# Moving half of one matmul term to VectorE in an eight-core gated convolution kernel

**Profile.** The page is one execution under the profiler, slowest core; times in us unless marked ns, Lnnn a source line. Parts: engine busy times, 40 slices in busy tenths (PEclk is TensorE's granted clock), DMA queues, the critical chain, the costliest instruction groups (busy, mean ns, idle before and its releaser), DMA issues.

```text
span 140.8 us, 3843 instructions; the slowest of 8 cores (139.0 to 140.8 us)
## 1 busy us (share of the span) xinstructions
PE 121.8 (87%) x1430; PEld 64.8 (46%) x1430; DVE 112.9 (80%) x229; ACT 79.8 (57%) x148; POOL 96.7 (69%) x174
## 2 busy tenths in 40 slices
PE   0139999999996998999999999999999995997930
PEld 0129998565443344444444444444444432544400
DVE  0769999879917999998999899999997956277870
ACT  5342349262526749747856685576746636094770
POOL 7760679995989989996799599859985953200030
PEclk9999999999999999999999999999999999999996
DMA  4898998998989038958973977579638945003006
GB/s 139 178 286 275 216 213 174 212 222 187 212 193 210 1 80 208 222 128 181 222 174 85 217 170 165 126 169 218 138 81 199 205 102 194 5 0 149 0 22 276
DMA packets 12130, 22.71 MB, mean 161 GB/s; under 512 B 2256, under 2 KB 4560, under 8 KB 12112
## 3 DMA queue, kind: packets, MB, share of 16 engines
q1 hardware_dynamic: 12112, 22.47, 65.7%
HBM read 2.96 MB, written 2.10 MB: 36 GB/s over the span
## 4 chain that ended last, share of the span: by engine, by line
PE 67%; POOL 11%; ACT 5%; issue 5%; DMA 5%; DVE 3%; SPq 1%; POOLq 0%; DVEq 0%; ACTq 0%
PE zps L985 36%; PE zps L944 9%; PE wps L1077 8%; DMA xin<-x_in 5%; PE wps L1066 5%; PE hps L1011 2%; POOL gate L442 2%; POOL hl L417 1%; PE sps L1044 1%; ACT slope L588 1%; PE zps L1077 1%; PE hps L1054 1%; ACT xin L633 1%; POOL small L397 1%; ACT junk L579 1%
## 5 line engine op out<-in xcount | busy, mean ns | idle before, releaser
L985 PE MATMUL zps<-rep,whi 128*32 128x512 f16 (+1 forms) x768 | 64.6, 384 | 1.9 <-issue 1.9
L985 PE MATMUL zps<-rep,wlo 128*32 128x512 f16 (+1 forms) x384 | 38.0, 383 | 0.0
L985 PEld LDWEIGHTS zps<-rep,whi 128*32 128x32 f16 (+1 forms) x768 | 20.7, 96 | 28.4 <-issue 9.5
L588 ACT ACTIVATE slope<-zps,slope_b,par 128x1024 f32<-128x1024 f32 (+1 forms) x17 | 19.3, 1144 | 11.9 <-PE zps L985 11.9
L844 DVE SCALAR_TENSOR_TENSOR pre<-zps,bias,slope 128x1024 f32<-128x1024 f32 (+1 forms) x17 | 20.7, 1218 | 4.5 <-ACT slope L588 4.5
L442 POOL TENSOR_TENSOR gate<-gx,colp 128x1024 f32<-128x1024 f32 x8 | 19.8, 2471 | 6.4 <-DVE pre L893 6.1
L417 POOL TENSOR_TENSOR hl<-gx,hl 128x1024 f16<-128x1024 f32 x7 | 14.5, 2068 | 0.7 <-ACT hl L553 0.2
L1077 PE MATMUL wps<-wsum,v_blk 128*128 128x512 f32 x28 | 13.8, 615 | 0.0
L985 PEld LDWEIGHTS zps<-rep,wlo 128*32 128x32 f16 (+1 forms) x384 | 10.3, 96 | 7.4
L579 ACT ACTIVATE junk<-gate,small 128x1024 bf16<-128x1024 f32 x8 | 9.2, 1146 | 7.1 <-POOL small L447 7.1
L866 DVE SCALAR_TENSOR_TENSOR gate<-thw,gate 128x1024 f32<-128x1024 f32 x8 | 12.5, 1558 | 0.9 <-POOL gate L442 0.9
(11 more groups left out here) (165 smaller groups left out, 219.7 us busy)
## 6 DMA issues: line engine op xcount, KB each, us to landing
rep<-hl SPq DMA_DIRECT2D x64, 136.0 KB, 3.1
rep<-hl SPq DMA_DIRECT2D x32, 131.8 KB, 2.9
rep<-hl SPq DMA_DIRECT2D x32, 127.5 KB, 3.1
xin<-x_in SPq DMA_DIRECT2D x3, 512.0 KB, 7.9
out<-xin SPq DMA_DIRECT2D x3, 512.0 KB, 3.1
xin<-x_in SPq DMA_DIRECT2D x2, 256.0 KB, 3.2
w_cat<-cat_in SPq DMA_DIRECT2D x1, 512.0 KB, 9.7
out<-xin SPq DMA_DIRECT2D x2, 256.0 KB, 3.0
```

The costliest lines, as they stand in the source:

```text
L588: a.activation(slope[k][:, at], zps[k][:, at], ACT.Identity, bias=col("slope_b", la, k), scale=vec[f"a_b{k + 1}"][la]).then_inc(sem(f"slop ...
L985: ins = t.matmul(zps[k][g * CG:(g + 1) * CG, half * HALF:(half + 1) * HALF], w[0:used, la, k, d, :], rows, start=(d == 0 and p == 0), stop ...
```

**Timings so far.**

| what | before |
|---|---|
| time, median of 3 runs | 142.96 us (142.66 to 143.28) |
| profiled execution: its time; span of the slowest core | 142.56 us; 140.8 us |
| busy: TensorE, VectorE, ScalarE, GpSimd | 121.8, 112.9, 79.8, 96.7 us |
| busy from 72 to 86 us: TensorE, VectorE, GpSimd | 13.99, 13.35, 11.86 of 14 us |
| busy from 114 to 128 us: TensorE, VectorE, GpSimd | 12.05, 7.97, 2.95 of 14 us |
| variance plus epsilon in two columns, VectorE L826 | 0.46 us |
| granted TensorE clock in both stretches | 1.00 |

**Computes.**

```python
gx = x.reshape(b * 32, 32, h, w)
hw = einsum(w_hw, concat(mean(gx, 3), mean(gx, 2))) + b_hw
gate = gx * sigmoid(x_h) * sigmoid(x_w)
x1 = (gate - mean(gate)) * rsqrt(var(gate) + EPS) * gn_w + gn_b
br1 = prelu(conv3x3(gx, w_b1)) + gx
br2 = prelu(conv3x3(gx, w_b2, dilation=2)) + gx
x2 = einsum(w_cat, concat(br1, br2)) + b_cat
x11, x21 = softmax(mean(x1)), softmax(mean(x2))
weights = einsum(x11, x2) + einsum(x21, x1)
out = gx * sigmoid(weights)
```

**Modification.** Half of the gx term (pixels 0 to 511) is no longer made by three float16 matmuls for blocks 0 to 6: VectorE adds gx times `v12_base` to `pre[0]` behind the first prelu, and it passes through `weights` with the rest. The first float32 matmul of that half then starts the bank. The last block keeps both halves on TensorE. The first branch's matmuls read 96 partitions (the fourth block of its weights is zero) in all blocks, not only in the first two, and no longer wait for the shift-3 copies. GpSimd takes the mean of the gate one place sooner than the next iteration's `gate_columns`. ScalarE takes `gates(2)` and `exponent(0)` ahead of the rest. The variance plus epsilon is written once and read as a broadcast.

```diff
@@ deviation, variance (layer 1; layer 0 alike)
-                g.tensor_tensor(sm("rs", n, 2), sm("veps", n, 2), nums[:, 0:2], ALU.pow).then_inc(sem("rs"), 1)
+                g.tensor_tensor(sm("rs", n, 2), sm("veps", n).broadcast_to([P, 2]), nums[:, 0:2], ALU.pow).then_inc(sem("rs"), 1)
-                v.tensor_scalar(sm("veps", n, 2), sm("var", n).broadcast_to([P, 2]), 0.0, 4 * EPS, ALU.max,
+                v.tensor_scalar(sm("veps", n), sm("var", n), 0.0, 4 * EPS, ALU.max,
                                 ALU.add).then_inc(sem("veps"), 1)
@@ GpSimd's order
-                      [(gate_mean, 0), (gate_columns, 1), (deviation, 2), (half_scale, 2), (normalise, 2), (low, 2),
+                      [(gate_columns, 1), (deviation, 2), (half_scale, 2), (normalise, 2), (low, 2), (gate_mean, 1),
                        (gate_rstd, 0), (totals, 1)],
-                      [(gate_mean, 0), (gate_rstd, 0), (final, -1)])
+                      [(gate_rstd, 0), (final, -1)])
@@ ScalarE's prologue
-                       (square_x, 3), (slope1, 0), (slope2, 0), (square_gate, 0)],
+                       (square_x, 3), (slope1, 0), (slope2, 0), (square_gate, 0), (gates, 2), (exponent, 0)],
@@ setup_bases
+                dve.wait_ge(sem("bases"), 1)
+                then(v.reciprocal(single["v12_base"][:], base))
+                then(v.tensor_tensor(single["v12_base"][:], single["v12_base"][:], single["v12"][:], ALU.mult))
@@ sum_second
                 need(dve, "pre1", n)
+                if n.n < LAST:
+                    need(dve, "pre_gx", n)
@@ new
+            def sum_gx(n):
+
+                need(dve, "pre1", n)
+                need(dve, "gx", n)
+                at = slice(0, HALF)
+                v.scalar_tensor_tensor(pre[0][:, at], gx[n.n % 4][:, at], col("v12_base", n.layer), pre[0][:, at], ALU.mult,
+                                       ALU.add).then_inc(sem("pre_gx"), 1)
@@ VectorE's order
-                       (setup_bases, 0), (variance, 3), (gate_rows, 1), (prelu2, 0), (setup_low_blocks, 0)],
+                       (setup_bases, 0), (sum_gx, 0), (variance, 3), (gate_rows, 1), (prelu2, 0), (setup_low_blocks, 0)],
                       [(prelu2, -1), (branch_sums, -1), (sum_second, -1), (logits, -1),
-                       (row_sums, 2), (variance, 2), (softmax, -1), (sum_gate, -1), (prelu1, 0),
+                       (row_sums, 2), (variance, 2), (softmax, -1), (sum_gate, -1), (prelu1, 0), (sum_gx, 0),
@@ conv_part
-                    if k == 1 or n.n > 1:
+                    if k == 1:
                         need_last_block(pe, n)
-                used = P - CG if n.n < 2 and k == 0 else P
+                used = P - CG if k == 0 else P
@@ weights_gx, weights
-                for half in range(2):
+                for half in range(0 if n.n == LAST else 1, 2):
-                        ins = t.matmul(weights_bank(n)[:, at], v_blk[:, n.layer], sum_of(n)[:, at], start=False, stop=True)
+                        ins = t.matmul(weights_bank(n)[:, at], v_blk[:, n.layer], sum_of(n)[:, at],
+                                       start=(at.start == 0 and n.n < LAST), stop=True)
```

More of the change, by code:

```diff
@@ L168, in build @@
                                "least_v", "size_v", "small_v", "v_base", "vs_base", "vs_base_r", "whole_v",
-                               "per_share", "half_tanh")}
+                               "per_share", "half_tanh", "v12_base")}
         def col(name, la, k=None):
@@ L814, in variance @@
                 if n.layer == 0:
-                    v.tensor_scalar(sm("veps", n, 2), hps[:, VAR].broadcast_to([P, 2]), EPS / GX ** 2, None,
+                    v.tensor_scalar(sm("veps", n), hps[:, VAR], EPS / GX ** 2, None,
                                     ALU.add).then_inc(sem("veps"), 1)
```

**Forecast.** The prediction took VectorE to become the pace in the middle, with gains only at the two ends: +0.7 (middle) - 0.6 (start) - 1.6 (end) = -1.5 us, giving 141.4 us, range 140.2 to 142.9.

**Outcome.** New time over old: 1.0182, so slower.

The changed kernel takes 145.57 us (median of three executions) against 142.96 us: the ratio is 1.0182, 95% interval 1.0146 to 1.0218, slower by 1.8%. The forecast was 141.4 us. The profiled execution took 145.57 us, with a span of 143.8 us on core 2.

What follows compares the result with a forecast made beforehand.

Steps and rivals of the forecast that it cites:

- the forecast's start and middle: Up to block 6: start gains 0.6 us as a VectorE wait shrinks, middle loses 0.7 us over four blocks.
- the gain at the end: Last block: its first branch no longer needs the last four shift-3 copies, so it begins sooner; -1.6 us.
- the operation makes VectorE the pace: Middle: the added 512-column operation costs VectorE 0.75 us a block, the narrower variance returns perhaps 0.25 us; VectorE sets the pace.
- the 0.66 us taken from TensorE: Middle: three of six matmuls a block leave TensorE, half of 1.32 us; this turns into waits for VectorE.
- A block takes 13.43 us, four blocks +0.7 us: Middle: 13.24 - 0.31 + 0.75 - 0.25 = 13.43 us a block, about 0.2 us longer than before.
- The start gains 0.6 us: Start: ScalarE's exponent no longer stands behind the gate's square, removing most of VectorE's 2.88 us wait; 0.6 us taken.
- The strongest way to a slower kernel: Operation 1.0 us beside GpSimd, variance saves nothing: 13.93 us a block, five blocks +3.4 us, 144.8 us; slower by over 0.5%: 0.10.

**Why the prediction was wrong.**

The forecast was 141.4 us, and the kernel took 145.6. The main cause is the granted clock of TensorE at the end, which the forecast put at nothing. The change takes three of six matmuls from the next to last block; TensorE then idles 1.30 us instead of 0.65 before the last block's shares, and on one or two of eight cores the clock falls from 1.00 to 0.50 for up to 7 us of the last matmuls. Measured from the first convolution, core 2's last VectorE operation ended at 115.63 us and that of a core whose clock held at 112.30: 3.3 us. In the spans 2.3 us of it shows, 143.8 us against 141.5 us on core 0, the slowest whose clock held. With those three matmuls put back, their result unused, the ratio to the kernel before fell from 1.0182 to 1.0043, about 2.0 us, although TensorE had more to do. The second cause is VectorE: with the whole term back on TensorE the ratio was 0.9949, another 1.3 us.

The clock alone does not explain the missed gain. With the three matmuls put back the clock held, and the kernel was still 0.6 us slower than before, where the forecast had it 1.5 us faster. Two more terms had failed. VectorE was 1.7 us late by block 6, where the forecast's start and middle came to +0.1 us. And the gain at the end, put at 1.6 us, was there in full on one core only.

Worked out on the slowest cores, from the first convolution to VectorE's last operation: 112.74 us (core 1, before) + 1.73 (block 6's branch sum later) - 2.16 (the wait for the last copies gone) + 3.33 (clock) = 115.64, and 115.63 was measured (core 2, changed). The clock's term is itself core 2's end less that of a core whose clock held, so the agreement says only that what follows the last block's branch sum did not change otherwise (7.50 us before, 7.51 now).

Point by point:

- *TensorE is full, VectorE nearly; the operation makes VectorE the pace, and the 0.66 us taken from TensorE buys nothing in the middle.* Right as far as it goes. VectorE's wait for ScalarE's slope vanished, and TensorE waited for VectorE instead (3.3 us in five waits for the sum with the gate).
- *A block takes 13.43 us, four blocks +0.7 us.* Right in size, by luck: from block 2 to 6 it was 53.35 us against 52.57, +0.78 us. But a period was 12.98 us where the operation took 0.75 us, as the variance saved 0.31 us and the gate's second half 0.39 us (1.21 instead of 1.60), and about 13.7 us where it took 1.45, in two of the four blocks.
- *The start gains 0.6 us, as ScalarE's exponent goes ahead of the gate's square.* It gained 0.48 us at block 1 (28.44 against 28.92) and lost it at once: from block 1 to 2 went 14.76 us instead of 13.39. The sum with the gate took 2.35 instead of 1.28 us beside GpSimd's multiplication, which GpSimd's new order had put there: with the added operation gone and the new order kept, that stretch was still 14.68 us. The forecast had no term for the order of GpSimd; this is the step that failed ahead of the middle, worth 1.4 us (14.76 - 13.39). With the old order put back that sum took 1.28 us, and the added operation 0.75 us in the steady blocks. That is no remedy, as block 1 then came 3.1 us later.
- *The end gains 1.6 us, as the last block's first branch does not wait for the last copies.* The mechanism was right, and the gap of 1.95 us is gone: on the core I had read, the stretch from block 6's branch sum to the last block's fell by 2.16 us. But I took one core's wait for all. On the others the same stretch had only 0 to 0.7 us to lose, and core 7, with a span of 140.2 us, had 0.2 us. So the slowest span, 140.8 us, could come down to 140.0 by it, 0.8 us, not 1.6.
- *Nothing was said of the clock.* The forecast read a granted clock of 1.00 and held it fixed, while it took matmuls away just where the last block's chain leaves TensorE idle. This is the step that failed with the most weight: 2.0 of the 2.6 us by which the kernel became slower.
- *The strongest way to a slower kernel* was priced at 144.8 us by an operation stretched beside GpSimd. Stretching was real, but VectorE's lateness from all causes was 1.7 us by block 6, not 3.4. That this figure lies near the measured 145.6 us is luck, as it holds nothing for the clock.

On the stretching, the Trainium skill, "SBUF — State Buffer", section "Who interferes with whom", says that a VectorE instruction with two SBUF inputs contends with a GpSimd instruction that reads SBUF, as an exclusive lock, and that issue order decides who is blocked. The traces agree. The added operation took 0.75 us alone and 1.45 us begun inside GpSimd's 1.20 us, ending 0.54 us after it; the sum with the gate took 1.28 us alone and 2.35 us begun inside GpSimd's 2.37 us, ending 1.07 us after it. The prelu, which reads PSUM, kept 1.28 us even inside GpSimd's multiplication of the gate (44.18 to 45.46 us, inside 44.00 to 46.35). On the clock, "TensorE: Matmul & The Clock Gate", section "What's actually happening", in the Trainium skill, names two states, 1.2 and 2.4 GHz. The trace agrees: stretches read 0.50 or 1.00, and values between stand only where a stretch holds the edge (0.84 from 129 to 130 us).

What stays open: why only some cores fall after the same idle time of 1.30 us, and why the wait for constants in the run with GpSimd's old order grew to 3.09 us (1.1 us in the changed kernel). There the mean of the gate, held up for 1.18 us on GpSimd, comes before the square and the slope on ScalarE; that chain is read from the trace, not tested.

**What to carry to other kernels.**

Work on an engine that waits often is not free to remove: look where the idle time lands, and whether the granted clock survives it on every core; here three matmuls with no use were worth 2 us. Before an elementwise operation with two SBUF inputs goes to VectorE, lay it over GpSimd's timeline, for its length there can double, and a reorder on GpSimd can do the same to operations nobody touched. Read a wait on all cores before it is counted as a gain of the slowest one.

**What was not expected of the hardware.**

The clock fell after short idle times, and not after each. In the run with the operation moved ahead of the second prelu, it fell on core 0 about 0.6 us after an idle time of 1.03 us had ended. In the changed kernel, 1.51 us of idle time at 58 us made no core fall, and 1.30 us at 129 us made two. In the kernel before, the 1.95 us of core 1 at 116 us made nothing fall either. So in these runs the length of one gap does not decide it; what does, they don't settle.

Collisions moved rather than vanished. With the operation moved ahead of the second prelu, it took 0.74 us but the gate's second half 1.60 us; in the changed kernel they took 1.45 and 1.21 us. Where both were short, the period was 12.98 us.
